# Attention with relative position tables: two score banks, three small banks, paired table products, one key transfer, all sums on GpSimd

### Which function is being tuned?

```python
q, k, v = heads(x @ Wq + bq), heads(x @ Wk + bk), heads(x @ Wv + bv)   # x = layernorm(input)
attn = jnp.einsum('bqd,bkd->bqk', q, k) / np.sqrt(HD)
rel_bias_h = jnp.einsum('bhwc,hkc->bhwk', rq, Rh)
rel_bias_w = jnp.einsum('bhwc,wkc->bhwk', rq, Rw)
attn = (attn.reshape(b * NH, h, w, h, w) + rel_bias_h[:, :, :, :, None] + rel_bias_w[:, :, :, None, :]).reshape(b * NH, hw, hw)
attn = jax.nn.softmax(attn, axis=-1)
out = jnp.einsum('bqk,bkd->bqd', attn, v)
...
x = input + out @ Wp + bp
t = x + shared_expert(layernorm(x)) + top2_experts(layernorm(x))
```

### What was edited?

- Two PSUM banks for scores in place of three, and three for small work in place of two.
- GpSimd adds all eight key tiles; the denominator product reads psum_acc alone.
- A table product for two query tiles is made as products of 64 partitions x 256 columns, for heads 0 and 1 and for heads 2 and 3, on two banks; its table keeps two heads' columns instead of four.
- Keys are written to DRAM once (high and low part) and read in three transfers; before, the high part was written twice and read once.
- At a batch change, the second half of the tokens gets a place of its own, in g_flat; both are loaded earlier, normalising moves from VectorE to ScalarE, transposes come at other slots, and keys are made as early as in other groups.

```diff
-ST_BANKS = 3
-MISC_BANKS = 2
+ST_BANKS = 2
+MISC_BANKS = 3
...
-SUMMED = 7
+SUMMED = 8
...
-G_AT = (10, 11, 13, 14)
+G_AT = (11, 13)
 PROJ_AT = (18, 23, 27, 29)
-K_AT, K_LATE = (9, 16), (17, 22)
+K_AT = (9, 16)
 V_AT, VT_AT = (17, 22), (19, 25)
-T_AT = (24, 25, 26, 28, 32 + 7, 32 + 8, 32 + 12, 32 + 16)
+V_EARLY, VT_EARLY = (16, 21), (19, 23)
+X_AT, LN_AT = (1, 21), (11, 27)
+T_AT = (22, 24, 25, 26, 29, 31, 33, 39)
...
-            k_at = K_AT if (gi + 1) % GROUPS else K_LATE
+            k_at = K_AT
...
-            put(("kin", gi + 1), sp=n + (4 if (gi + 1) % GROUPS else 6.5))
+            put(("kin", gi + 1), sp=n + 4)
...
+            v_at, vt_at = (V_EARLY, VT_EARLY) if gi % GROUPS == 1 and gi + 2 < NG else (V_AT, VT_AT)
...
-            put(("x", tb, 0), sp=at + 8)
-            put(("ln", tb, 0), ve=at + 16, gp=at + 16)
-            put(("x", tb, 1), sp=at + 29)
-            put(("ln", tb, 1), ve=at + 32 + 2, gp=at + 32 + 2)
+            put(("x", tb, 0), sp=at + X_AT[0])
+            put(("ln", tb, 0), ve=at + LN_AT[0], gp=at + LN_AT[0])
+            put(("x", tb, 1), sp=at + X_AT[1])
+            put(("ln", tb, 1), ve=at + LN_AT[1], gp=at + LN_AT[1])
             for t in range(TT):
                 n = at + T_AT[t]
-                put(("norm", tb, t), ve=n - 1)
+                put(("norm", tb, t), act=n - 1)
...
+        x_second = g_flat[:, 1:4, :].rearrange("p t n -> p (t n)").rearrange("p (t n) -> p t n", n=C)
+        xn = lambda tb, t: x_second[:, t - 4, :] if tb and t >= 4 else xt[:, t % 4, :]
...
-        rel_g = sb("rel_g", [P, 2, 2, HG, REL + 1], F32R)
+        rel_g = sb("rel_g", [P, 2, 2, 2, REL + 1], F32R)
...
-        st_ps = (bank[0], bank[1], bank[2])
+        st_ps = (bank[0], bank[1])
         mx_ps = (bank[3], bank[4])
         pv_ps = bank[5]
-        misc_ps = (bank[6], bank[7])
+        misc_ps = (bank[2], bank[6], bank[7])
...
-                        sp.wait_ge(misc_full, done(("T", tb, 3) if quad else ("T", tb - 1, TT - 1)))
+                        if quad:
+                            sp.wait_ge(g_out, (tb * UNITS) * 8 * 16)
+                            sp.sem_inc(dma_carry, 1)
+                            sp.wait_ge(x_in, 2 * tb * 16)
+                        else:
+                            sp.wait_ge(misc_full, done(("T", tb - 1, TT - 1)))
                         sp.sem_inc(dma_carry, 1)
-                        sp.dma_start(xt[:, :, :], tiles(x, tb * TT + 4 * quad, 4)).then_inc(x_in, 16)
+                        sp.dma_start(x_second[:, :, :] if quad else xt[:, :, :], tiles(x, tb * TT + 4 * quad, 4)).then_inc(x_in, 16)
...
-                        high, low = k_rows[gi % 2, 0:2 * P * TOK], k_rows[gi % 2, 2 * P * TOK:3 * P * TOK]
-                        sp.dma_start(high.rearrange("(p a n) -> p a n", a=2, n=TOK)[:, :, cols],
-                                     staging[:, 0, 1:2, :].broadcast_to([P, 2, HALF]).bitcast(F32)).then_inc(k_out[h], 16)
-                        sp.dma_start(low.rearrange("(p n) -> p n", n=TOK)[:, cols], staging[:, 1, 1].bitcast(F32)).then_inc(k_out[h], 16)
+                        sp.dma_start(k_rows[gi % 2].rearrange("(p a n) -> p a n", a=2, n=TOK)[:, :, cols],
+                                     staging[:, :, 1, :].bitcast(F32)).then_inc(k_out[h], 16)
...
-                        sp.dma_start(K[0:2 * D, gi % 2, :, A, :].bitcast(F32),
-                                     high.rearrange("(j d n) -> d j n", j=HG, n=TOK)).then_inc(k_moved, 16)
-                        sp.dma_start(K[0:D, gi % 2, :, B, :].bitcast(F32),
-                                     low.rearrange("(j d n) -> d j n", j=HG, n=TOK)).then_inc(k_moved, 16)
+                        parts = k_rows[gi % 2].rearrange("(j d a n) -> a d j n", j=HG, a=2, n=TOK)
+                        for row in (0, 1):
+                            sp.dma_start(K[row:2 * D:2, gi % 2, :, A, :].bitcast(F32), parts[0]).then_inc(k_moved, 16)
+                        sp.dma_start(K[0:D, gi % 2, :, B, :].bitcast(F32), parts[1]).then_inc(k_moved, 16)
...
+                if n >= 2:
+                    gp.wait_ge(ln_rstd, n + 1)
+                    nc.gpsimd.tensor_tensor(away[:, :], mv[:, :, 0], rstd[:, :], ALU.mult).then_inc(ln_away, 1)
+                    gp.wait_ge(ln_away, 2 * n - 3)
+                    nc.gpsimd.tensor_scalar(away[:, :], away[:, :], -1.0, None, ALU.mult).then_inc(ln_away, 1)
...
+                        if (double, pair) == (0, 0) and u % UNITS == 0 and u:
+                            act.wait_ge(misc_full, done(("T", u // UNITS, TT - 1)))
+                        to = g_flat[:, 2 * double:2 * double + 2, :].rearrange("p t (a n) -> p t a n", a=2)[:, :, :, pair * P:pair * P + P]
+                        nc.scalar.activation(to, ps[:, :].rearrange("p (t a n) -> p t a n", t=2, a=2), ACT.Copy).then_inc(misc_hi, 1)
...
+                elif s[0] == "norm":
+                    tb, t = s[1:]
+                    act.wait_ge(ln_away, 2 * (LN["ln", tb, t // 4] - 1))
+                    nc.scalar.activation(xn(tb, t), xn(tb, t), ACT.Identity, bias=away[:, t % 4:t % 4 + 1],
+                                         scale=rstd[:, t % 4:t % 4 + 1]).then_inc(xn_ready, 1)
...
-                    split_mm(ps[:, :], [(staging[:, 0, h, cols], staging[:, 1, h, cols], wide(rel_g[:, 0]), wide(rel_g[:, 1]))]
-                             ).then_inc(misc_full, 1)
+                    if pair == 0:
+                        if double == 0:
+                            pe.wait_ge(misc_free, freed(("q", u)))
+                            if u == 0:
+                                pe.wait_ge(rel_ready, 1 + 2 * HG)
+                        continue
+                    both = (misc_ps[(MISC[s] - 1) % MISC_BANKS], ps)
+                    for t2 in range(2):
+                        t = 2 * double + t2
+                        cols, to = slice(t * P, t * P + P), slice(t2 * 2 * P, (t2 + 1) * 2 * P)
+                        for n, (a, c) in enumerate(((0, 0), (0, 1), (1, 0))):
+                            for heads in range(2):
+                                rows = slice(heads * 2 * D, (heads + 1) * 2 * D)
+                                last = mm(both[heads][:, to], staging[rows, a, h, cols], wide(rel_g[rows, c]), start=n == 0, stop=n == 2)
+                                if t2 == 1 and n == 2:
+                                    last.then_inc(misc_full, 1)
...
-                    for last_kt in range(2):
-                        for j in range(HG):
-                            of = PT[:, (HG * (u * KT + KT - 1) + j) % PT_BUFS, :] if last_kt else psum_acc[:, j, :]
-                            last = mm(ps[j * D:j * D + D, :], ones[:, :], of, start=not last_kt, stop=last_kt == 1)
+                    for j in range(HG):
+                        last = mm(ps[j * D:j * D + D, :], ones[:, :], psum_acc[:, j, :], start=True, stop=True)
```

More of the change, by code:

```diff
@@ L95, in timetable @@
     for t in range(QT):
-        put(("G", 0, t), pe=z + 10 + t)
-        put(("hi", "G", 0, t), act=z + 11 + t)
+        put(("G", 0, *divmod(t, 2)), pe=z + 10 + t // 2 * 2)
+        put(("hi", "G", 0, *divmod(t, 2)), act=z + 11 + t // 2 * 2)
         both(("T", 0, 4 + t), z + 11 + t, 1, 2)
@@ L122, in timetable @@
     for t in range(QT):
-        put(("G", 1, t), pe=z + 31 + 2 * t)
-        put(("hi", "G", 1, t), act=z + 32 + 2 * t)
+        put(("G", 1, *divmod(t, 2)), pe=z + 31 + t // 2 * 4)
+        put(("hi", "G", 1, *divmod(t, 2)), act=z + 32 + t // 2 * 4)
     put(("gout", 1), sp=z + 39)
@@ L167, in timetable @@
             for t in range(QT):
-                n = at + G_AT[t]
-                put(("G", v, t), pe=n)
-                put(("hi", "G", v, t), act=n + 1)
+                n = at + G_AT[t // 2]
+                put(("G", v, *divmod(t, 2)), pe=n)
+                put(("hi", "G", v, *divmod(t, 2)), act=n + 1)
             put(("gout", v), sp=n + 1)
-            put(("gin", v), sp=n + 5)
+            put(("gin", v), sp=n + 6)
         if u:
@@ L197, in timetable @@
                 put(("kout", gi + 1, half), sp=n + (1.5 if half == 0 else 2))
-            put(("kin", gi + 1), sp=n + (4 if (gi + 1) % GROUPS else 6.5))
+            put(("kin", gi + 1), sp=n + 4)
         if h == 1 and gi + 1 < NG:
+            v_at, vt_at = (V_EARLY, VT_EARLY) if gi % GROUPS == 1 and gi + 2 < NG else (V_AT, VT_AT)
             for half in range(HALVES):
[L201 to L204, removed]
+                product(("v", gi + 1, half), at + v_at[half])
+                put(("lo", "v", gi + 1, half), ve=at + v_at[half] + 1)
+                put(("vt", gi + 1, half), pe=at + vt_at[half])
+                put(("lo", "vt", gi + 1, half), ve=at + vt_at[half] + 1)
         if h == 1 and gi + 2 < NG:
@@ L265 @@
 LN = number(ORDER["ve"], lambda s: s[0] == "ln")
-NORM = number(ORDER["ve"], lambda s: s[0] == "norm")
 MAX = number(ORDER["pe"], lambda s: s[0] == "max")
@@ L316, in attention @@
         rstd = sb("rstd", [P, 4])
+        away = sb("away", [P, 4])
```

(56 more changed lines are left out.)

### What does the profiler show before the change?

How to read it: one execution, slowest core, us unless ns; L and a number is a source line. 1 busy time by engine, 2 the same in 40 slices (tenths; PEclk the granted TensorE clock), 3 DMA queues, 4 the chain that set the end, 5 groups by cost and what they waited for, 6 DMA issues and landing times. The chain is left out here.

```text
span 2522.7 us, 30624 instructions
## 1 busy us (share of the span) xinstructions
PE 2268.0 (90%) x11056; PEld 1653.6 (66%) x11056; DVE 1286.2 (51%) x2239; ACT 995.7 (39%) x1593; POOL 1420.3 (56%) x1007
## 2 busy tenths in 40 slices
PE   4799888999889998899898299999999999999997
PEld 2455545555455555455554188888888888888886
DVE  5566666666656666566674345544323323323232
ACT  2254444444445454444544123222334333343341
POOL 4166555666456565566558412212686776777763
PEclk8699999999999999999999589999999999999999
DMA  6444433535244443436410421211444444544542
GB/s 217 97 115 112 105 92 91 153 86 128 72 108 120 129 120 82 103 91 167 119 47 7 161 63 39 51 51 26 164 132 139 137 124 130 153 114 132 140 104 25
DMA packets 252870, 267.77 MB, mean 106 GB/s; under 512 B 120880, under 2 KB 212784, under 8 KB 245424
## 3 DMA queue, kind: packets, MB, share of 16 engines
q1 hardware_dynamic: 227344, 173.65, 26.5%
q0 software_dynamic: 25376, 92.17, 13.0%
HBM read 169.43 MB, written 96.13 MB: 105 GB/s over the span
## 5 line engine op out<-in xcount | busy, mean ns | idle before, releaser
L654 ACT ACTIVATE PT<-bank 128x512 f32<-128x512 f32 x768 | 455.8, 597 | 665.8 <-PE bank L886 638.3
L757 DVE TENSOR_REDUCE nm<-bank 128x1 f32<-128x512 f32 x768 | 518.7, 686 | 332.7 <-PE bank L867 331.2
L586 POOL TENSOR_TENSOR psum_acc<-psum_acc,PT 128x512 f32<-128x512 f32 x480 | 606.1, 1289 | 113.0 <-ACT PT L654 108.5
L1435 DVE TENSOR_TENSOR bank<-bank,gated 128x512 f32<-128x512 f32 x156 | 109.2, 700 | 565.5 <-PE bank L1468 565.3
L1468 PE MATMUL bank<-hT_hi,ws_hi 128*128 128x512 f32 x936 | 369.8, 395 | 22.3 <-POOL ws_lo L1124 17.8
L867 PE MATMUL bank<-K,Q 128*128 128x512 f32 x768 | 331.7, 447 | 58.4 <-DMA Q<-q_rows 40.2
L1124 POOL TENSOR_TENSOR ws_lo<-raw,ws_hi 128x2304 fp32r<-128x2304 f32 x57 | 304.0, 5346 | 121.9 <-ACT ws_hi L1219 121.5
L1468 PE MATMUL bank<-hT_hi,ws_lo 128*128 128x512 f32 x936 | 370.9, 396 | 0.0
L1468 PE MATMUL bank<-hT_lo,ws_hi 128*128 128x512 f32 x936 | 370.4, 396 | 0.0
L586 POOL TENSOR_TENSOR psum_acc<-PT 128x512 f32<-128x512 f32 x96 | 129.5, 1355 | 387.7 <-ACT PT L654 384.6
L885 PE MATMUL bank<-Q,K 128*128 128x512 f32 x768 | 320.8, 418 | 20.2 <-DMA Q<-nmT 19.7
(11 more groups left out here) (178 smaller groups left out, 3158.5 us busy)
## 6 DMA issues: line engine op xcount, KB each, us to landing
g_rows<-g_flat SPq DMA_DIRECT2D x192, 128.0 KB, 2.6
Q<-q_rows SPq DMA_DIRECT2D x72, 256.0 KB, 4.5
k_rows<-staging SPq DMA_DIRECT2D x24, 512.0 KB, 3.1
q_rows<-staging SPq DMA_DIRECT2D x24, 512.0 KB, 3.1
K<-k_rows SPq DMA_DIRECT2D x12, 1024.0 KB, 7.9
g_skewed<-g_rows SPq DMA_DIRECT2D x192, 64.0 KB, 2.7
out<-ring SPq DMA_DIRECT2D x9, 768.0 KB, 4.0
w_hi<-w_split SPq DMA_DIRECT2D x33, 192.0 KB, 3.5
```

The costliest lines, as they stand in the source:

```text
L586: nc.gpsimd.tensor_tensor(psum_acc[:, j, :], slot(s[1] - 1) if kt == 1 else psum_acc[:, j, :], slot(s[1]), ALU.add).then_inc(sum_done, 1)
L654: nc.scalar.activation(PT[:, n % PT_BUFS, :], st_ps[n % ST_BANKS][:, :], ACT.Exp).then_inc(exp_done, 1)
L757: nc.vector.tensor_reduce(nm[:, i % 2, i // 2:i // 2 + 1], mx_ps[i % 2][:, :], AX.X, ALU.max, negate=True).then_inc(mx_done, 1)
L1435: nc.vector.tensor_tensor(u_ps[K % 2][:, :], u_ps[K % 2][:, :], gated[:, K % 2, :], ALU.mult).then_inc(hid_done, 1)
```

### What were the times without the change?

| what | value |
|---|---|
| time, median of 3 runs | 2520.7 us (2520.62 to 2525.5) |
| profiled execution | 2524.44 us, span 2522.7 us |
| TensorE (PE) busy | 2268.0 us, 90% |
| GpSimd (POOL) busy | 1420.3 us, 56% |
| VectorE (DVE) busy | 1286.2 us, 51% |
| ScalarE (ACT) busy | 995.7 us, 39% |
| granted TensorE clock, mean | 0.955 |
| HBM traffic | 105 GB/s over the span |

### Did it help?

Faster: a run takes 3.3% less time than it did.

The changed kernel took 2,439.2 us (median of 4 runs, 2,434.94 to 2,445.51) against 2,522.8 us for the kernel before on the same chip: a ratio of 0.9668, 95% interval 0.9646 to 0.969. It is 84 us faster, where 2,570 us was forecast.

A forecast was written before the change was run, and what follows sets the result against it. The prediction took GpSimd, close behind a nearly full TensorE, to bind attention's units after the change. From 2,521 us, +95 for steady units and -45 for batch changes gave 2,570 us, range 2,470 to 2,620.

The forecast's parts named there:

- the length of a unit: Attention loop: from about 104 to 1,402 us, less some 20 us for each of three batch changes, over 32 units: 38.5 us.
- 40.7 us of GpSimd work and hand-over: GpSimd per attention unit: 37.6 us for 28 sums and a split, plus 3.1 us from denominator product to next sum.
- forecast loss of 95 us: Attention's 29 steady units: mean length rises from 38.5 to 41.8 us, +3.3 us each, +95 us in all.
- cost of GpSimd's sums: GpSimd in attention: 28 sums a unit instead of 24, 4 at 1.356 and 24 at 1.288 us, plus a 1.302 split.
- second estimate: GpSimd early in a unit: waits for exponentials, twenty sums end 44.3 us after the last denominator; 42.7 after savings.
- what a lost score bank costs: Score banks in attention: fewer cost little, since an exponential takes 0.6 us against over 1 us between scores.
- gain at the batch changes: Three batch changes: earlier keys, a second token buffer and spread-out transposes give back 15 us each, -45 us.
- TensorE's savings in tables and denominator: TensorE per attention unit: 0.9 us of denominator and up to 1.4 of table products saved, but turning into waiting.
- The way named as the strongest to the other side: Attention: GpSimd's lag stays hidden, TensorE keeps most of 2.3 us a unit, batch changes vanish: about 2,430 us; faster 0.24.

### Why was the prediction wrong?

The main cause of the gain is the third bank for small work, and next to it the batch change. With three score banks and two small ones put back into the changed kernel it took 2,503.9 us, 64.6 of the 84 us gained; with the batch change put back (keys late, tokens loaded, normalised and transposed as before), 2,476.9 us, 37.7; with both, 2,524.1 us, the whole gain (the kernel before: 2,523.0 on that chip). Each is worth more with the other in place (the banks 47.2 us without the new batch change, the batch change 20.2 without the banks), so that 64.6 and 37.7 add up to more than the gain.

- **The step that failed was the length of a unit.** A unit is four heads and half the queries of a batch. The prediction took 32 units of 38.5 us (its own terms, 104 to 1,402 us less three times 20, give 38.7), and set against them 40.7 us of GpSimd work and hand-over, so that GpSimd would bind. There are 24 units, and an ordinary one took 51.87 us. Set against that, the same 40.7 us leave 11 us free. The count stood in the constants (12 heads in groups of four are three groups, not four) and in the profile: 96 instructions sum the second key tile, four a unit. The forecast loss of 95 us was instead a gain of 28.4 us over 15 ordinary units. With GpSimd adding seven key tiles again, and the rest as changed, the kernel took 2,445.1 us, 5.9 more: not clear of the scatter, but no gain of 10 us, which a GpSimd that binds would have given.
- **The cost of GpSimd's sums themselves was right.** They took 1.286 us each, and where nothing else fills a unit they do bind: the last interval between two denominator products lasted 39.40 us, near the 40.7 forecast, GpSimd was busy 36.23 of them, and TensorE waited 8.1 us for it before the last denominator. That interval grew from 35.4 to 39.4 us. It happens once, not 29 times.
- **A second estimate fell with the same length.** GpSimd waits for exponentials early in a unit, and from there its remaining twenty sums were forecast to end 44.3 us after the last denominator product. Against 51.87 us that leaves room; against 38.5 it didn't.
- **The banks were judged from the wrong side.** The prediction asked only what a lost score bank costs, and was right that it is little: with two score banks and two small ones the kernel took 2,508.2 us, against 2,503.9 with three and two, their intervals overlapping. This is the second step that failed: it gave no term at all to the third small bank, without which the kernel took 2,503.9 to 2,508.2 us, 65 to 69 more. A transpose of tokens held its bank until ScalarE and VectorE had read it, 3.2 us in one case; with two banks the second next small product waits, and the scores behind it in TensorE's order too. The profile before showed a part of this: seven rows of TensorE's waits for small banks, 19.4 us from 130 to 1300 us. With the banks alone changed these rows are gone, and the kernel gained 15.4 us. The other parts of the change make small banks scarcer: with two of them and sums, tables and key transfer changed these waits were 39.7 us, and with the new batch change too 57.1 us; a third small bank left 0.8 and 4.6 us of them, and the gain of the banks was 47.2 and 64.6 us. The Trainium skill, in Perfetto Trace Analysis, Optimizing Tensor Performance, asks that independent groups of matmuls rotate through different PSUM banks, so that emptying one overlaps with the next group; by that rule, the runs with two and three small banks agree, at 2,508.2 and 2,439.2 us with the same two score banks.
- **The gain at the batch changes was about right in size, by luck:** 45 us were forecast, and the six intervals lost 56.0, of which 11.3 are what six ordinary intervals gained as well (6 x 1.89). But a good part of it is the banks': with the new batch change on the old banks these intervals took 359.9 us, with the old one on the new banks 358.4, with both new 319.0. With nothing but the keys late again the kernel took 2,455.0 us, 15.8 of the 37.7; TensorE stood 8.9 us before the first row maxima of a batch, as it had stood 8.4 us before the change. The rest of the 37.7 was not taken apart.
- **TensorE's savings in tables and denominator were forecast at 1.4 and 0.9 us a unit, and to turn into waiting. They are smaller, and with three small banks they reach the time in the intervals at full clock.** Table products of two 64-partition halves do overlap (0.98 us for two query tiles against 1.7), but these durations reach into the products beside them. With the full table products put back an ordinary interval had 0.6 us more of busy TensorE (47.16 against 46.54) and was 0.6 us longer; with the second half of the denominator product put back both were 0.7 us. In the whole kernel the medians rose by 6.5 and 5.9 us, not clear of the scatter. With two small banks there was waiting, but not behind GpSimd. Paired products fill two banks at a time: TensorE's waits for emptied banks of table products grew from 5.0 us (11 waits) before to 12.6 us (22) when only sums, tables and key transfer were changed, and that kernel gained nothing (ratio 0.9995). The Trainium skill, in TensorEngine Tiling (Array Packing), Gotcha 1: PSUM Pressure, says that row tiling raises the pressure on PSUM, as different row tiles write to different banks. The waits of 12.6 us against 5.0 agree. On the kernel before, the banks alone gained 15.4 us; with the paired tables, eight sums and one key transfer in place and the batch change old, 47.2. Which of those three parts lifts it was not tried; the waits point to the pairs.

The way named as the strongest to the other side, that GpSimd's lag stays hidden and the batch changes vanish, ended at 2,430 us. That is close to the measured 2,439.2, by luck: it counted on 2.3 us a unit of TensorE's own savings, and had no term for the bank.

### What carries over to other kernels?

Before arguing that one engine sets the pace, count the units from an instruction that occurs a fixed number of times in each, and take a unit's length from two marks in the timeline, not from a total divided by a remembered count. When PSUM banks are dealt out, ask for each pool how long a result holds its bank until its last reader is done, against how soon the in-order engine wants the next: short small work with two readers on busy engines can need the third bank more than the large, regular work. What a product costs is the change of a whole interval at full clock, not its duration in the trace, which overlaps its neighbours'. And undo parts in pairs as well as one by one: here two parts that cost 64.6 and 37.7 us alone made up 84.9 together, and the rest of the change gained nothing without them.

### What did the runs show that was not expected?

- A shortage of banks is spread over many rows, and part of it is not a wait at all. With the old banks put back into the changed kernel, ten rows of waits for small banks, 130 to 1300 us, add up to 57.1 us against 4.6, the largest being 15.2. From the first denominator product to the last TensorE stood idle 135.0 us against 90.2, and was busy 1,079.5 us against 1,064.5. Of these 15.0 us more, 12.5 lie in the first intervals of the three batch changes, where the granted clock was 0.95, 0.95 and 0.97 against 1.00 in all three with the third small bank; in the first of them it stood idle 10.3 us against 5.8.
- The trace's durations promised 1.4 us a unit from the paired table products, about 35 us in all; an ordinary interval became 0.6 us shorter, just as much as TensorE's busy time in it fell.
